# Turned maxima in the ring of score banks, and a reordered opening of the second projection

**Profiler page.** One profiled execution on the slowest core, in us unless ns is written; L12 is line 12 of the kernel. 1 busy time (PEld: TensorE's weight loads), 2 busy tenths in 40 slices (PEclk: granted clock), 3 DMA queues, 4 the chain that ended last, 5 costly groups with the idle time before them and its releaser, 6 DMA issues. The chain is left out here.

```text
span 2997.7 us, 53380 instructions
## 1 busy us (share of the span) xinstructions
PE 2733.3 (91%) x20496; PEld 1986.9 (66%) x20496; DVE 1825.7 (61%) x3098; ACT 1311.4 (44%) x2497; POOL 1525.4 (51%) x1420
## 2 busy tenths in 40 slices
PE   7999799999982899979999999999986989699999
PEld 6888577777761677755555555555544777578777
DVE  5433577777754655427777777777737887443443
ACT  1112366666652333315666666666652333122222
POOL 0000488888875344306888888888873443000000
PEclk9999799999995899988999999999996999899999
DMA  6653444444437799732323232323214331412211
GB/s 240 218 205 141 121 124 129 122 125 130 127 84 170 190 213 231 193 124 69 87 73 86 73 86 73 86 73 85 74 37 141 97 98 42 153 41 99 99 36 36
DMA packets 215197, 346.98 MB, mean 116 GB/s; under 512 B 37760, under 2 KB 122368, under 8 KB 214944
## 3 DMA queue, kind: packets, MB, share of 16 engines
q1 hardware_dynamic: 214944, 343.56, 39.1%
HBM read 215.48 MB, written 126.89 MB: 114 GB/s over the span
## 5 line engine op out<-in xcount | busy, mean ns | idle before, releaser
L768 DVE TENSOR_REDUCE cross_shift<-cross_mx 128x1 f32<-128x1024 f32 x512 | 590.4, 1210 | 129.4 <-PE cross_mx L567 129.4
L698 ACT ACTIVATE cross_weights<-cross_et 128x512 f32<-128x512 f32 x1024 | 536.8, 600 | 216.1 <-PE cross_et L584 209.2
L737 POOL TENSOR_TENSOR cross_chain<-cross_chain,cross_weights 128x1024 f32<-128x1024 f32 x192 | 456.5, 2416 | 0.0
L764 DVE CUSTOM_DVE_ANT_0 self_mx<-self_mx,self_tri 128x128 f32<-128x128 f32 (+7 forms) x512 | 374.9, 777 | 70.1 <-PE self_mx L567 64.8
L567 PE MATMUL cross_mx<-cross_k_stack,cross_q_stack 97*128 97x512 f32 x1024 | 366.7, 441 | 21.5 <-DMA cross_k_stack<-len_mask 19.7
L737 POOL TENSOR_TENSOR cross_chain<-cross_weights 128x1024 f32<-128x1024 f32 x128 | 312.4, 2441 | 135.0 <-ACT cross_weights L698 135.0
L698 ACT ACTIVATE self_weights<-self_et 128x512 f32<-128x512 f32 x576 | 302.3, 603 | 178.9 <-PE self_et L584 176.3
L584 PE MATMUL cross_et<-cross_q_stack,cross_k_stack 99*128 99x512 f32 x1024 | 331.5, 404 | 1.0 <-ACT cross_weights L698 0.9
L727 POOL TENSOR_TENSOR self_pair<-self_weights 128x896 f32<-128x896 f32 (+3 forms) x256 | 329.2, 1309 | 0.0
L567 PEld LDWEIGHTS cross_mx<-cross_k_stack,cross_q_stack 97*128 97x128 f32 x1024 | 161.7, 192 | 137.4 <-DVE cross_shift L768 67.7
L601 PE MATMUL cross_acc<-cross_weights,cross_v 128*32 128x256 f32 x4096 | 250.6, 386 | 0.0
(11 more groups left out here) (240 smaller groups left out, 4846.2 us busy)
## 6 DMA issues: line engine op xcount, KB each, us to landing
self_k_stack<-k_split SPq DMA_DIRECT2D x192, 128.0 KB
self_q_stack<-q_split SPq DMA_DIRECT2D x192, 128.0 KB
cross_k_stack<-k_split SPq DMA_DIRECT2D x192, 128.0 KB
cross_q_stack<-q_split SPq DMA_DIRECT2D x192, 128.0 KB
proj_raw<-in_xt SPq DMA_DIRECT2D x16, 1024.0 KB, 8.4
v_heads<-proj_v_batch SPq DMA_DIRECT2D x8, 2048.0 KB, 8.5
q_split<-proj_stage0hi SPq DMA_DIRECT2D x16, 512.0 KB, 3.7
q_split<-proj_stage0lo SPq DMA_DIRECT2D x16, 512.0 KB, 4.7
```

The costliest lines, as they stand in the source:

```text
L698: act.activation(pt[n % 2][buffer][:, at:at + width], et[m % E_BANKS][:, 0:width], ACT.Exp, scale=SCALE)\
L737: pool.tensor_tensor(chain[n % 2][c][:, :], so_far[:, :], pt[n % 2][i][:, :], ALU.add).then_inc(sum_done, 1)
L764: dve.tensor_tensor_reduce(out=scores(n, j, 0, end), in0=scores(n, j, 0, end), in1=tri_sb[:, S - end:S], scale=-1.0, scalar=3e38, op0=ALU.add,
L768: dve.tensor_reduce(out, scores(n, j, 0, S), AX.X, ALU.max, negate=True).then_inc(mx_read, 1)
```

**Timings so far.**

- median of three runs: 2980.63 us
- profiled execution, its own time: 2999.41 us
- its span: 2997.7 us
- PE busy: 2733.3 us (91%)
- PEld busy: 1986.9 us (66%)
- DVE busy: 1825.7 us (61%)
- ACT busy: 1311.4 us (44%)
- POOL busy: 1525.4 us (51%)
- 370 to 870 us (inside the causal attention): PE 499.99 of 500 us, granted clock 1.00
- 870 to 1350 us (second projection, mostly): PE 364.09 of 480 us, granted clock 0.86
- 1350 to 2250 us (attention over the context, mostly): PE 885.11 of 900 us, granted clock 0.98

**Task.**

```
def mha(x, kv, Wq, Wk, Wv, mask, causal):      # x [4,1024,512], 16 heads of 32
    Q = einsum('bsd,hdk->bhsk', x, Wq) * m     # K, V the same from kv
    energy = einsum('bhsk,bhtk->bhst', Q, K)
    lengths = sum(energy[:, :, 0, :] != 0, axis=-1)      # keys behind it are masked
    score = softmax(masked energy / sqrt(32))            # causal: later keys masked too
    return (einsum('bhst,bhtk->bhsk', score, V) * m), heads side by side

x1 = layernorm(x + mha(x, x, W1, mask0, causal=True))    # mask0, mask1: rows that aren't all 0
x2 = layernorm(x1 + mha(x1, context, W2, mask1, causal=False))
x3 = layernorm(x2 + fc2(relu(fc1(x2))))                  # masked by mask0
out = x3 + softmax(x3 @ context^T) @ context
```

**Change tried.** Three things. In the attentions the turned maxima lose their own slot in the two `mx` buffers and take a slot in the ring of three `et` banks, between two score blocks of the head before; two semaphores of their own go with them. In the second projection the absolute sums of the next batch's tiles (`abs_x`, `mask0`) move from the front to the end of each step, behind the evictions (`first_half`, `second_half`). And the second and third weights are loaded into the value buffer `vb`, not into `raw`, so that both source loads and the splits of the weights move.

```
 attend
-            yield from head(0, LATE)
-            yield ((0, TURN),)
-            yield from head(1, EARLY)
-            for n in range(HEADS - 1):
-                yield from head(n + 1, LATE)
-                yield ((n + 1, TURN),)
-                yield from head(n + 2, EARLY)
+            for n in range(HEADS):
+                yield from head(n, LATE)
+                yield from head(n + 1, EARLY)
...
+        def turn_number(n):
+            return 1 + (NE + 1) * (n - 1) + FIRST if n else 0
+        def block_number(n, k):
+            return 1 + (NE + 1) * n + k + (k >= FIRST)
         def turned(n):
-            return mx[place[n, TURN][0]][0:NC, 0:P]
+            return et[turn_number(n) % E_BANKS][0:NC, 0:P]
+        def scored(n, k):
+            return et[block_number(n, k) % E_BANKS]
...
+            def bank_free(number):
+                if number - E_BANKS in users:
+                    n, k = users[number - E_BANKS]
+                    if k is None:
+                        pe.wait_ge(row_lo_done, n + 1)
+                    else:
+                        pe.wait_ge(exp_done, NE * n + k + 1)
             def turn_max(n):
-                pe.wait_ge(mx_read, number[n, TURN])
-                pe.transpose(turned(n), shift[n % 2][:, :], ident[:, :]).then_inc(mx_done, 1)
+                pe.wait_ge(mx_read, number[n, LATE[-1][-1]] + 1)
+                bank_free(turn_number(n))
+                pe.transpose(turned(n), shift[n % 2][:, :], ident[:, :]).then_inc(turn_done, 1)
 norm_project
+        w_raw = [raw[0][:, :, :]] + [vb[:, 8 * i:8 * i + 8, :]... for i in range(2)]
             def load_w(i):
-                wait(sp, w_split, i if i == 2 else 0)
-                sp.dma_start(raw[min(i, 1)][:, :, :], ...)
+                sp.dma_start(w_raw[i], ...)
             def load_source(b, h):
                 if b:
                     sp.wait_ge(split, 2 * (b - 1) + h + 1)
-                else:
-                    sp.wait_ge(w_split, 1 if h == 0 else 3)
+                elif h == 0:
+                    sp.wait_ge(w_split, 1)
...
                 if c == 5:
+                    load_source(0, 1)
+                if c == 6:
                     load_w(2)
...
             load_keep(0, 1)
-            load_source(0, 1)
...
 ScalarE, step(b, j)
-                    if j < NC:
-                        abs_x(b + 1, j)
...
+                if b + 1 < B and j < NC:
+                    abs_x(b + 1, j)
 VectorE, step(b, j)
-                if b == 0 and 1 <= j <= 2:
-                    split_source(0, j - 1)
+                if b == 0 and j == 1:
+                    split_w(1)
+                if b == 0 and 2 <= j <= 3:
+                    split_source(0, j - 2)
+                if b == 0 and j == 4:
+                    split_w(2)
...
-                    if j < NC:
-                        mask0(b + 1, j)
...
-                            split_w(2)
                         second_half(b, j // NG, j % NG, x)
+                if b + 1 < B and j < NC:
+                    mask0(b + 1, j)
 VectorE, opening
                 if c == 2:
                     split_w(0)
-                if c == 6:
-                    split_w(1)
```

More of the change, by code:

```diff
@@ L390, in attend @@
     READY = 3
-    TURN = NC
     EARLY = ((0, 1), (2, 3), (7,)) if causal else ((0,), (1,), (2,), (3,))
@@ L419, in attend @@
     CUTS = tuple(i for half in TILES for i in half)
+    FIRST = half_end[HALVES // 2 - 1]
     def query_tile_blocks(j):
@@ L458, in attend @@
         mx_read = s.sem("mx_read")
-        row_hi_done = s.sem("row_hi_done")
+        turn_done, row_hi_done, row_lo_done = s.sem("turn_done"), s.sem("row_hi_done"), s.sem("row_lo_done")
         row_in = [s.sem(f"row_in{i}") for i in range(2)]
@@ L494, in scores @@
             return mx[buffer][:, at + a:at + z]
+        def turn_number(n):
+            return 1 + (NE + 1) * (n - 1) + FIRST if n else 0
+        def block_number(n, k):
+            return 1 + (NE + 1) * n + k + (k >= FIRST)
         def turned(n):
-            return mx[place[n, TURN][0]][0:NC, 0:P]
+            return et[turn_number(n) % E_BANKS][0:NC, 0:P]
+        def scored(n, k):
+            return et[block_number(n, k) % E_BANKS]
+        users = {turn_number(n): (n, None) for n in range(HEADS)}
+        users.update({block_number(n, k): (n, k) for n in range(HEADS) for k in range(NE)})
         def weights(n, i, a, z):
@@ L526, in max_rows @@
                 sp.dma_start(f32(qst[n % RING][K_MAX:K_MAX + 1, :]), f32(row_hi[n % 2][:, :])).then_inc(row_in[n % 2], 16)
-                sp.wait_ge(mx_read, number[n, TURN] + 1)
+                sp.wait_ge(row_lo_done, n + 1)
                 sp.dma_start(f32(qst[n % RING][K_MAX + 1:K_EXP, :]), f32(row_lo[n % 2][:, :])).then_inc(row_in[n % 2], 16)
@@ L569, in max_tiles @@
                     last.then_inc(mx_done, 1)
+            def bank_free(number):
[5 more added lines that the diff above has]
+                        pe.wait_ge(exp_done, NE * n + k + 1)
             def turn_max(n):
-                pe.wait_ge(mx_read, number[n, TURN])
-                pe.transpose(turned(n), shift[n % 2][:, :], ident[:, :]).then_inc(mx_done, 1)
+                pe.wait_ge(mx_read, number[n, LATE[-1][-1]] + 1)
+                bank_free(turn_number(n))
+                pe.transpose(turned(n), shift[n % 2][:, :], ident[:, :]).then_inc(turn_done, 1)
             def exp_block(n, k):
-                m = NE * n + k
                 if k == 0:
                     pe.wait_ge(row_in[n % 2], 32 * (n // 2 + 1))
-                wait(pe, exp_done, m - E_BANKS + 1)
+                bank_free(block_number(n, k))
                 at = 0
                 for i, a, z in BLOCKS[k][2]:
-                    last = pe.matmul(et[m % E_BANKS][:, at:at + z - a], kst[n % RING][0:K_EXP, i * P:(i + 1) * P],
+                    last = pe.matmul(scored(n, k)[:, at:at + z - a], kst[n % RING][0:K_EXP, i * P:(i + 1) * P],
                                      qst[n % RING][0:K_EXP, a:z], start=True, stop=True)
@@ L697, in exps @@
                 act.wait_ge(et_done, m + 1)
-                act.activation(pt[n % 2][buffer][:, at:at + width], et[m % E_BANKS][:, 0:width], ACT.Exp, scale=SCALE)\
+                act.activation(pt[n % 2][buffer][:, at:at + width], scored(n, k)[:, 0:width], ACT.Exp, scale=SCALE)\
                    .then_inc(exp_done, 1)
@@ L770, in max_rows @@
             def max_rows(n):
-                dve.wait_ge(mx_done, number[n, TURN] + 1)
+                dve.wait_ge(turn_done, n + 1)
                 wait(dve, row_in[n % 2], 32 * (n // 2))
@@ L775, in max_rows @@
                 dve.wait_ge(row_hi_done, n + 1)
-                dve.tensor_tensor(row_lo[n % 2][:, :], turned(n), f32(row_hi[n % 2][:, :]), ALU.subtract).then_inc(mx_read, 1)
+                dve.tensor_tensor(row_lo[n % 2][:, :], turned(n), f32(row_hi[n % 2][:, :]), ALU.subtract).then_inc(row_lo_done, 1)
             for i in range(RING):
@@ L861, in norm_project @@
         rden = s.sb("rden", [P, NC, B * H])
+        w_raw = [raw[0][:, :, :]] + [vb[:, 8 * i:8 * i + 8, :].rearrange("p h x -> p (h x)").rearrange("p (t n) -> p t n", t=ND)
+                                     for i in range(2)]
         den_sb = f32(st[1][1][0:B * H, :])
@@ L896, in load_w @@
             def load_w(i):
-                wait(sp, w_split, i if i == 2 else 0)
-                sp.dma_start(raw[min(i, 1)][:, :, :], weights[i].rearrange("(t p) n -> p t n", p=P)).then_inc(w_in, 16)
+                sp.dma_start(w_raw[i], weights[i].rearrange("(t p) n -> p t n", p=P)).then_inc(w_in, 16)
             def load_tile(b, c):
@@ L1123, in abs_x @@
                 wait(act, abs_done, n)
-                wait(act, abs1_done, NC * b + max(0, c - 3))
+                wait(act, abs1_done, NC * b + max(0, c - 3 if b == 0 else c - 2))
                 act.activation(abs_out[:, :], x[n % R][:, :], ACT.Abs, accum_out=abs_sum[n % R][:, 0:1]).then_inc(abs_done, 1)
@@ L1136, in abs_x1 @@
                 wait(act, abs1_done, n)
-                act.wait_ge(abs_done, NC * b + min(NC, c + 4))
+                act.wait_ge(abs_done, NC * b + min(NC, c + 4 if b == 0 else c + 3))
                 act.activation(abs_out[:, :], x[n % R][:, :], ACT.Abs, accum_out=abs_sum[n % R][:, 1:2]).then_inc(abs1_done, 1)
@@ L1256, in split_w @@
                 dve.wait_ge(w_in, 16 * (i + 1))
-                dve.tensor_copy(w_hi[i][:, :, :], raw[min(i, 1)][:, :, :]).then_inc(w_split_hi, 1)
+                dve.tensor_copy(w_hi[i][:, :, :], w_raw[i]).then_inc(w_split_hi, 1)
                 dve.wait_ge(w_split_hi, i + 1)
-                dve.tensor_tensor(w_lo[i][:, :, :], raw[min(i, 1)][:, :, :], f32(w_hi[i][:, :, :]), ALU.subtract)\
+                dve.tensor_tensor(w_lo[i][:, :, :], w_raw[i], f32(w_hi[i][:, :, :]), ALU.subtract)\
                    .then_inc(w_split, 1)
```

**Effect.** Change in run time: -0.7%.

The kernel after takes 2966.62 us (median of six runs, 2960.47 to 2972.53), beside 2982.32 us for the kernel before on the same chip (2977.73 to 2990.26). The ratio is 0.993, 95% interval 0.9913 to 0.9948: about 21 us faster (15 to 26). The two medians alone lie 15.7 us apart, a ratio of 0.9947, at the near end of that interval.

The account below looks back on a forecast made before the run. Attentions were taken as paced by VectorE's maxima, ScalarE's exponentials and two PSUM bank rings, the second projection's start by transfers. Gains of 14 + 8 + 0, about 20 us, gave 2961 us, range 2942 to 2976.

Parts of the forecast that it names:

- The attention term: Causal attention: second group behind each turn of the maxima no longer waits for the low row; 8 us, about half of 17.8.
- The cross attention: Cross attention: the 12.0 us of low-row waits go, but next groups wait for reductions anyway; 0 to 3 us, summed as 0.
- The opening: Second projection's start: sums behind evictions let transposes run inside the 22.36 us TensorE gap; 12 to 17 us, summed as 14.
- The next z tile: Opening of the second projection: the next step starts with this tile's transpose, so the gap is not all gained.
- the moved split of the second weight: Opening of the second projection: moving this split out gives up to 3.5 us, part of it inside the 12 to 17.
- the additional source load ahead of the tiles: Second projection: one more 1 MB source load goes ahead of the next batch's z tile; no separate size given.
- The rival: Attentions: each head's third score block waits 0.2 us, 128 heads, while delayed x and z eat the gain; 2995 us; slower 0.05.

**Why the prediction was right, and which terms were mis-sized.**

The main cause of the gain is one wait in the causal attention: the second group of maxima behind each turn had to wait until the low row had been worked out of the turned maxima. With the turned maxima in the ring of score banks alone, the kernel took 2984.44 us against 2999.42 (ratio 0.995, 9 to 21 us faster); with the same ring and that one wait put back, 2998.91 us against 3002.22 (ratio 0.9998). The second projection's edits alone brought 7 us (2 to 11). The two parts add up to 22 us, and the whole change measured 21 (15 to 26).

- **The forecast of about 20 us less was right** (21 by the ratio, 15.7 by the two medians), and so were its range and direction. That it came so close is partly luck, as two terms were off in opposite directions: the attentions were put at 8 us and gave 15 (9 to 21) when changed alone; the second projection was put at 14 us and gave 7 (2 to 11).

- **The attention term: mechanism right, size too small.** The prediction said that the second group of maxima behind each turn would no longer wait for the low row, since that row's source had moved out of the two `mx` buffers, and counted about half of the listed 17.8 us. The wait is gone from the list, and the causal attention took 567.4 to 572.8 us in three traces without it and 577.8 to 579.7 in five with it. These are the timelines of one head before and after, PE:

```profile
602.49 0.27 PE L574 MATMUL self_mx<-all_ident,self_shift 128*8 128x128 f32 x1
...
603.45 0.68 PE L567 MATMUL self_mx<-self_k_stack,self_q_stack 97*128 97x384 f32 x2
...
604.50 0.63 PE L567 MATMUL self_mx<-self_k_stack,self_q_stack 97*128 97x512 f32 x2
```

```profile
598.23 0.27 PE L595 MATMUL self_et<-all_ident,self_shift 128*8 128x128 f32 x1
...
599.05 0.57 PE L578 MATMUL self_mx<-self_k_stack,self_q_stack 97*128 97x384 f32 x2
...
600.01 0.62 PE L578 MATMUL self_mx<-self_k_stack,self_q_stack 97*128 97x512 f32 x2
```

  In this head the second group's products start 0.82 us behind the turn instead of 0.96, and the third group's 1.78 instead of 2.01. Over the whole attention, from the first head's turn to the last's, it is 532.7 to 534.0 us in the three traces without the wait and 544.9 to 546.9 in the five with it: 12.3 us by the means, about 0.2 us a head, so the listed wait was mostly real time and not half. Some 4 us of this are given back at the two ends of the stage, which as a whole is 8.3 us shorter (570.5 beside 578.8). The timed runs give 15, with 9 at the near end of the interval. In the traces the second projection, too, is shorter where the wait is gone (432.3 us for both its columns beside 439.6 and 439.9 with the code of before, 418.6 beside 430.9 with that of after), but single traces don't settle whether something is gained there; what is shown is that all of the gain went when the wait was put back.

- **The cross attention gives nothing, as said.** Its waits for the low row (12.0 us, as waits of the weight load) are gone too, but the third group behind a turn must wait for a reduction. Before, it started 2.09 us behind the turn (1804.17 to 1806.26), after, 2.08 (1777.29 to 1779.37), and the stage took 908.7 and 909.1 us. Timelines of before and of after, PE and its weight loads:

```profile
1804.17 0.27 PE L574 MATMUL cross_mx<-all_ident,cross_shift 128*8 128x128 f32 x1
...
1805.13 0.30 PEld L567 LDWEIGHTS cross_mx<-cross_k_stack,cross_q_stack 97*128 97x128 f32 x2 [0.19 <-DVE cross_row_lo L776]
...
1805.21 0.64 PE L567 MATMUL cross_mx<-cross_k_stack,cross_q_stack 97*128 97x512 f32 x2
...
1806.26 0.30 PEld L567 LDWEIGHTS cross_mx<-cross_k_stack,cross_q_stack 97*128 97x128 f32 x2 [0.24 <-DVE cross_shift L768]
```

```profile
1777.29 0.27 PE L595 MATMUL cross_et<-all_ident,cross_shift 128*8 128x128 f32 x1
...
1778.10 0.42 PEld L578 LDWEIGHTS cross_mx<-cross_k_stack,cross_q_stack 97*128 97x128 f32 x2
...
1778.32 0.63 PE L578 MATMUL cross_mx<-cross_k_stack,cross_q_stack 97*128 97x512 f32 x2
...
1779.37 0.30 PEld L578 LDWEIGHTS cross_mx<-cross_k_stack,cross_q_stack 97*128 97x128 f32 x2 [0.24 <-DVE cross_shift L788]
```

  The second group's weight load starts 0.81 us behind the turn instead of 0.96, but its products only 1.03 instead of 1.04: here the products ahead covered the wait. From the first head's turn to the last's it is 860.6 us before and 860.8 after.

- **The opening: mechanism right for the sums, wrong for the staging.** The prediction let the transposes run inside the old gap once the absolute sums no longer stood ahead of the evictions. Moving the sums alone took the wait of 22.36 us down to 2.17, shortened the opening from 86.6 to 71.2 us, and gave 11 us (7 to 15) in the timed runs, near the 12 to 17 named. The next z tile then bounds the step, as the prediction said it would: TensorE waited 7.09 us for it. What failed is the staging of the second and third weights in the value buffer: the prediction gave the moved split of the second weight up to 3.5 us of gain and named the additional source load ahead of the tiles without a price of its own. Alone, the staging made the kernel 7 us slower (3 to 12). The first product did come earlier, 42.2 us behind the denominators' transpose beside 44.4 to 46.4 in the four traces without the staging. But the x and z tiles of the next batch now queue behind 2 MB requested a few microseconds before them, and with the sums still ahead of the evictions the transposes waited 31.58 us for x instead of 22.36. Beside the moved sums the staging cost less, if anything (7 us gained with both, 11 with the sums alone, and these intervals overlap). The z wait of 3.74 us in the changed kernel doesn't tell the two apart, as it was 7.09 us without the staging.

- **The transfers bound the opening, but not through one tile.** With the next batch's first two pairs of x and z tiles requested ahead of the 2 MB, the opening went from 69.2 to 63.1 us and its z wait vanished, yet the kernel came out at 0.9929 of before, as the whole change does (0.993): the next z tile, behind a mask load in SP's program that itself waited 16.1 us, then cost 9.59 us. So loads ahead of the tiles are shown as the cause of the z wait; that they are the cause of the staging's whole loss is argued from its trace and not shown.

- **The rival, the third score block waiting for the low row, did not come.** That wait would be listed as score products that wait for the row: with the ring alone it is 0.7 us in the cross attention and 0.5 us in the causal one, over the whole span. (The rival's own sum doesn't come out, either: 0.2 us over 128 heads are 25.6 us, and its 2995 us lies 14 us above the kernel before.)

**What to carry to other kernels.**

A small result that borrows a slot in a busy ring puts its reader's wait on whoever wants the slot next; give it the ring whose next user comes later, and count such a wait for most of its length where nothing else holds that engine up behind it (causal: 12.3 of 17.8 us between the turns), as nothing where the products ahead cover it and the next wait is on another engine (cross: nothing of 12.0 us). When a load moves ahead of another in one queue, price the one that is pushed back: freeing a buffer earlier, and with it letting 2 MB go ahead of a tile that a step was waiting for, made the kernel 7 us slower by itself. And test the parts of a mixed change apart: here the ring alone gave 15 us, the moved sums alone 11, and the staging alone lost 7. The ring with the moved sums and without the staging was not run; by this sum it would be the best of them, about 26 us faster (an estimate).

**What the runs showed of the hardware.**

TensorE's clock took back a little of the filled gap. In the kernel before, the first twelve products of the second step ran at a granted clock of 1.00 (2.4 GHz) and took 2.84 us (989.73 to 992.57). Behind the long wait came first 13.5 us of transposes and products at a granted clock of 0.51, so nearly all at the lower level of 1.2 GHz, in which PE was busy for 8.99 us. In the kernel after, the same twelve come right behind the 3.74 us wait for z, at a granted clock of 0.56 up to 969.6, so mostly at the lower level, and took 4.40 us (966.16 to 970.56). The stretches of before and of after (us, then busy time of PE, PEld, DVE, ACT and POOL, granted clock, DMA share, GB/s):

```profile
976.20:989.70 13.50, 8.99 (x27) 6.66 (x28) 5.50 (x5) 2.02 (x4) 0.00 (x0) 0.51 0.08 17
989.70:999.00 9.30, 9.30 (x46) 7.71 (x45) 8.69 (x12) 2.78 (x7) 6.43 (x4) 1.00 0.86 316
```

```profile
965.70:969.60 3.90, 3.86 (x12) 3.19 (x13) 3.67 (x4) 0.17 (x2) 0.00 (x0) 0.56 0.85 183
969.60:979.00 9.40, 9.40 (x45) 7.73 (x44) 9.19 (x12) 3.11 (x6) 7.21 (x7) 1.00 0.74 280
```

So 1.6 us of what the opening gained went into the slower products right behind it. Two more runs show the same: with the sums moved alone the twelve products took 4.87 us behind a z wait of 7.09 us (granted clock 0.54), with the second projection's edits alone 5.26 us behind 10.15 us; with the tiles requested first, where that wait is gone, 2.85 us. The Trainium skill, page "TensorE: Matmul & The Clock Gate", Part 1, says of this clock that "the default state is throttled, and activity releases the throttle"; the rows here agree, with 0.56 behind the wait and 1.00 in the stretch that follows in the kernel after, and 0.51 and then 1.00 in the kernel before.
